# A kernel of group norm, shift and blur: ScalarE takes one tile's statistics from VectorE, and the order around three tiles changes

## The chip, the cores and the metric

The kernel runs on all 8 cores of one Trainium2 chip. The time is in device microseconds (us) of the slowest core, the median of several executions. A separate profiled execution gave the trace; its slowest core is core 6, and all rows below are of core 6 unless they say otherwise.

## The reference

The input x is 32 images of 384 channels, 64 x 64 in fp32. The channels form 48 positions of 8 channels each, and every position has its own shift (a multiple of 16 in y and x) and its own small fraction. Cut to what matters:

```python
def _gn(v, G=32, eps=1e-5):
    g = v.reshape(B_, G, C_ // G, H_, W_)
    m = jnp.mean(g, axis=(2, 3, 4), keepdims=True)
    s = jnp.var(g, axis=(2, 3, 4), keepdims=True)
    return ((g - m) / jnp.sqrt(s + eps)).reshape(v.shape)

# inside the convolution layer
out = _displace(inp, off_round)                      # shift by whole pixels, zeros from outside
kern = jnp.exp(-(dx * dx + dy * dy) / (2.0 * SIGMA ** 2))   # 3 x 3, normalised to sum 1
out = lax.conv_general_dilated(out, kern, ..., feature_group_count=C)   # each channel by itself

x = x + layer(_gn(x), offset)
```

So each group of 12 channels needs its mean and variance over the image before any of its pixels can be normalised, and the output is x plus the shifted, blurred, normalised x. The blur is separable: three taps along the rows, three down the columns.

## The kernel before, in words

Each core has 12 tiles, numbered 0 to 11. A tile is 128 partitions (two positions of 64 rows each) by 4096 fp32 pixels, 2 MB. All 12 stay in SBUF. A tile goes through these steps:

- **Load.** SyncE issues all loads in order on one queue (`load`, line 319); tile 11's waits for a semaphore, since tile 1's shifted image borrows its slot.
- **Statistics** of each partition. VectorE takes those of the tiles in `VECTOR_STATS` (`tile_stats`: 8 `bn_stats` of line 618, then `bn_aggr` and two small ones). ScalarE takes the others (`mean_pass` and `square_pass`, lines 441 and 448: two passes over the whole tile, whose sums are kept and whose results nobody reads).
- **Groups.** A group of 12 channels crosses partitions and tiles. TensorE adds means with small masks (`means(r)`, line 341) in six rounds r; VectorE makes per-partition variances of them (`spread(r)`, lines 643 to 650); TensorE adds these for one tile (`variance(t)`); ScalarE takes the root (`root(t)`, line 454); VectorE the reciprocal (`finish(t)`, line 657). Round 0 needs the statistics of tiles 0 and 1, round 1 those of 1, 2, 3, round 2 of 2, 4, 5, round 3 of 4, 5, 6, round 4 of tiles up to 9, round 5 of all.
- **Normalise and shift.** ScalarE writes the shifted, normalised pixels to a work buffer (`normalise(t)`, line 478, behind `shift_of`, line 461).
- **Blur** (`blur(t)`), mostly VectorE: two row taps (lines 703 and 709), three column taps that add into the tile itself (lines 724 and 728). The row taps of tiles 2 and 5 are TensorE's instead (`row_taps`, lines 379 to 383, in three thirds): multiplications by diagonal matrices that `make_diagonals` (line 675) makes of an identity that comes by DMA. They start once tile 1 (for tile 2) or tile 2 (for tile 5) is blurred, since they share PSUM.
- **Store.** SyncE waits until a tile is blurred and issues its store behind the loads on the same queue (line 324), in the order 0, 1, 4, 2, 3, 7, 8, 5, 9, 10, 6, 11.

Each engine runs a fixed list of calls (`run_on_plan`), written by hand, and takes them in order; a call that waits holds all behind it. With a blur, the second argument of `blur` puts small calls between its steps. `run_off_plan` is for other shifts and does not run here. Before its list, each engine runs a prologue: offsets, two exponentials on ScalarE, masks on VectorE.

Of the kernel before, what the change touches and what calls it, by code (L numbers as in the profile page):

```python
# [58 lines left out]
TENSOR_ROWS = [2, 5]  # L59
VECTOR_ROWS = [t for t in STORE_ORDER if t not in TENSOR_ROWS]  # L60

VECTOR_STATS = [0, 1, 2, 5, 9]
SCALAR_STATS = [t for t in range(TILES) if t not in VECTOR_STATS]

ROUNDS = [[3], [7], [5], [6], [1, 0], [2, 4]]
# [53 lines left out]
def norm_shift_blur(nc, x, tables, plan_row, identity, out):  # L119
# [40 lines left out]
    with ctx:  # L160
# [265 lines left out]
        def _(act):  # L426
# [17 lines left out]
            def square_pass(t):  # L444
                n = SCALAR_STATS.index(t)

                act.wait_ge(means_done, n + 1)
                nc.scalar.activation(unread[:], tiles[:, slot(t), :], ACT.Square, bias=nmean_i[:, t:t + 1],  # L448
                                     accum_out=m2_i[:, t:t + 1], saturate=False).then_inc(squares_done, 1)

            def root(t):

                act.wait_ge(var_summed, rank(t) + 1)
                nc.scalar.activation(std[:, t:t + 1], var_ps[:, 0:1], ACT.Sqrt,  # L454
                                     bias=tapsum2_eps[:, t:t + 1], scale=tapsum2[:, t:t + 1]).then_inc(std_done, 1)
# [33 lines left out]

            def run_on_plan():  # L490
                root(0)
                normalise(0)
                mean_pass(3)
                square_pass(3)
                mean_pass(4)
                square_pass(4)
                root(1)
                normalise(1)
                mean_pass(6)
                square_pass(6)  # L500
                root(2)
                normalise(2, 0)
                normalise(2, 1)
                root(4)
                normalise(4)
                mean_pass(7)
                square_pass(7)
                normalise(2, 2)
                mean_pass(8)
                square_pass(8)  # L510
                root(5)
                mean_pass(10)
                normalise(5, 0)
                normalise(5, 1)
                root(3)
                normalise(3)
                root(7)
                square_pass(10)
                normalise(7)
                root(8)  # L520
                normalise(8)
                normalise(5, 2)
                mean_pass(11)
                square_pass(11)
                for t in LAST_TILES:
                    root(t)
                    normalise(t)

            def run_off_plan():
                for t in SCALAR_STATS[:-1]:  # L530
                    mean_pass(t)
                    square_pass(t)
                for t in EARLY_TILES:
# [19 lines left out]
        def _(dve):  # L553
# [200 lines left out]
                        do(what)  # L754

            def run_on_plan():
                tile_stats(0)
                tile_stats(1)
                tile_stats(2, [0])
                spread(0)  # L760
                tile_stats(2, [1])
                finish(0)
                zero_edge(0)
                zero_edge(1)
                zero_edge(2)
                make_diagonals(2)
                blur(0, {2: [(zero_edge, 4)]})
                tile_stats(5, [0])
                spread(1)
                tile_stats(5, [1])  # L770
                finish(1)
                blur(1, {0: [(spread, 2)], 1: [(free_last_slot, 1)], 2: [(finish, 2)], 3: [(spread, 3)]})
                finish(4)
                tile_stats(9, [0])
                blur(4)
                tile_stats(9, [1])
                blur(2, {2: [(finish, 5), (zero_edge, 5), (zero_edge, 3), (zero_edge, 7), (make_diagonals, 5)],
                         3: [(spread, 4)], 4: [(finish, 3)]})
                blur(3, {0: [(finish, 7)], 1: [(zero_edge, 8)]})
# [186 lines left out]
```

## Time and profile before

| | |
|---|---|
| time, median of 3 executions | 154.71 us (154.67 to 154.85) |
| profiled execution | 154.96 us, span of its slowest core 153.1 us |
| spans of cores 0 to 7 | 151.1, 152.5, 151.9, 151.9, 153.0, 153.0, 153.1, 152.0 us |
| VectorE busy | 118.8 us, 78% of the span |
| ScalarE busy | 80.1 us, 52% |
| TensorE busy | 49.7 us, 32% |
| moved by DMA | 50.5 MB, 330 GB/s over the span |

An engine's share is a mean over the whole span. The DMA share of a stretch is the mean over the core's 16 DMA engines, so 0.5 can be eight that work and eight that rest. In the rows of the timeline the bracket at the end tells how long the engine idled before the row, and what released it.

### The profile page before, as it was taken

How to read it: one execution, taken by the hardware profiler on the slowest of the kernel's cores; microseconds unless marked ns; L12 is line 12 of the kernel's file. 1: busy time of each engine (PE TensorE's matmuls, PEld its weight loads, DVE VectorE, ACT ScalarE, POOL GpSimd, SP SyncE). 2: the span in 40 equal slices, each digit the busy share in tenths (PEclk: the TensorE clock that was granted, in tenths of full speed). 3: DMA queues.
4: the chain of work that ended last, by engine and by line, in shares of the span. 5: the costliest groups of instructions: out<-in, count | busy, mean ns of one | idle time of the engine just before them, and what ended most of it. 6: DMA issues, size and time to landing. Idle time of an engine off the chain costs nothing.

```text
span 153.1 us, 1014 instructions; the slowest of 8 cores (151.1 to 153.1 us)
## 1 busy us (share of the span) xinstructions
PE 49.7 (32%) x296; PEld 31.4 (20%) x296; DVE 118.8 (78%) x202; ACT 80.1 (52%) x72; POOL 0.2 (0%) x4
## 2 busy tenths in 40 slices
PE   0000000210022421429999913899940510000000
PEld 0000000210021421424444413555520510000000
DVE  2006899995999849999999898999999769998000
ACT  3001300006999999949999699949950334400000
POOL 0000000000000000000000000000000000000000
PEclk9999999999999999999999995569996555555555
DMA  4999999999999999999999997869999799999993
GB/s 134 261 279 318 344 338 334 332 351 338 355 351 342 334 338 347 364 334 338 330 411 402 342 342 293 342 240 434 342 338 347 291 411 342 342 338 351 349 347 135
DMA packets 3755, 50.54 MB, mean 330 GB/s; under 512 B 545, under 2 KB 674, under 8 KB 674
## 3 DMA queue, kind: packets, MB, share of 16 engines
q1 hardware_dynamic: 3456, 50.33, 93.6%
q10 hardware_dynamic: 290, 0.10, 0.3%
q8 instruction: 4, 0.07, 0.2%
q14 instruction: 5, 0.04, 0.1%
HBM read 25.27 MB, written 25.17 MB: 329 GB/s over the span
## 4 chain that ended last, share of the span: by engine, by line
DVE 56%; PE 12%; issue 9%; DMA 7%; ACT 7%; DVEq 0%; ACTq 0%
DVE tiles L728 16%; DVE pieces L618 12%; DVE tiles L724 9%; DMA work<-plan_row 7%; DVE work L703 6%; DVE work L709 5%; PE rowblur_ps L379 4%; PE rowblur_ps L383 4%; PE rowblur_ps L381 4%; ACT work L478 3%; DVE rowblur_ps L709 1%; ACT tiles L478 1%; DVE mask L603 1%; DVE mean_var L625 1%; ACT unread L441 1%
## 5 line engine op out<-in xcount | busy, mean ns | idle before, releaser
L448 ACT ACTIVATE unread<-tiles,nmean_i 128x4096 fp8e4<-128x4096 f32 x7 | 25.9, 3707 | 0.2
L441 ACT ACTIVATE unread<-tiles 128x4096 fp8e4<-128x4096 f32 x7 | 25.2, 3604 | 0.1
L618 DVE BATCH_NORM_STATS2 pieces<-tiles 128x6 f32<-128x512 f32 x40 | 24.5, 678 | 0.0
L341 PE MATMUL nmean_ps<-nmean_i,mask 128*64 128x1 f32 x112 | 8.4, 222 | 49.1 <-DVE m_i L630 31.5
L728 DVE SCALAR_TENSOR_TENSOR tiles<-work,ratio,tiles 128x1568 f32<-128x1568 f32 (+11 forms) x18 | 20.5, 1137 | 0.6
L341 PEld LDWEIGHTS nmean_ps<-nmean_i,mask 128*64 128x64 f32 x112 | 8.0, 180 | 49.9 <-DVE m_i L630 31.6
L728 DVE SCALAR_TENSOR_TENSOR tiles<-rowblur_ps,ratio,tiles 128x1472 f32<-128x1472 f32 (+7 forms) x10 | 17.4, 1749 | 0.1
L341 PE MATMUL var_ps<-var_i,mask 128*64 128x1 f32 x112 | 8.6, 244 | 26.1 <-DVE var_i L650 19.0
L454 ACT ACTIVATE std<-var_ps,tapsum_eps,tapsum 128x1 f32<-128x1 f32 x12 | 4.1, 341 | 24.6 <-PE var_ps L341 24.6
L478 ACT ACTIVATE work<-tiles,shift,scale 128x1024 f32<-128x1024 f32 (+4 forms) x15 | 16.6, 1125 | 0.4
L379 PE MATMUL rowblur_ps<-work,diagonal 128*128 128x512 f32 (+1 forms) x24 | 13.8, 660 | 1.5 <-DVE tiles L728 1.5
L703 DVE SCALAR_TENSOR_TENSOR work<-work,ratio 128x1568 f32<-128x1568 f32 (+5 forms) x9 | 10.4, 1159 | 4.2 <-ACT work L478 3.8
L341 PEld LDWEIGHTS var_ps<-var_i,mask 128*64 128x64 f32 x112 | 7.7, 210 | 27.7 <-DVE var_i L650 19.5
L383 PE MATMUL rowblur_ps<-work,diagonal 128*128 128x512 f32 (+1 forms) x24 | 12.6, 611 | 0.0
L381 PE MATMUL rowblur_ps<-work,diagonal 128*128 128x504 f32 (+1 forms) x24 | 12.4, 600 | 0.0
L709 DVE SCALAR_TENSOR_TENSOR work<-work,ratio 128x1504 f32<-128x1504 f32 (+5 forms) x9 | 10.0, 1115 | 0.2
L724 DVE TENSOR_TENSOR tiles<-work,tiles 128x1568 f32<-128x1568 f32 (+5 forms) x9 | 9.9, 1097 | 0.3
L461 ACT ACTIVATE shift<-nmean_g,scale 128x1 f32<-128x1 f32 x12 | 3.5, 293 | 12.1 <-DVE scale L657 12.1
L724 DVE TENSOR_TENSOR tiles<-rowblur_ps,tiles 128x1536 f32<-128x1536 f32 (+2 forms) x5 | 8.6, 1710 | 0.9 <-PE rowblur_ps L383 0.7
L568 DVE TENSOR_TENSOR frac<-table 128x24 f32<-128x24 f32 x1 | 0.2, 182 | 10.3 <-DMA work<-plan_row 10.3
L379 PEld LDWEIGHTS rowblur_ps<-work,diagonal 128*128 128x128 f32 x24 | 5.4, 234 | 6.3 <-issue 5.1
L381 PEld LDWEIGHTS rowblur_ps<-work,diagonal 128*128 128x128 f32 x24 | 5.2, 218 | 5.9 <-issue 4.6
(44 smaller groups left out, 34.8 us busy)
## 6 DMA issues: line engine op xcount, KB each, us to landing
tiles<-x SPq DMA_DIRECT2D x12, 2048.0 KB, 36.6
out<-tiles SPq DMA_DIRECT2D x12, 2048.0 KB, 11.2
diagonal<-identity ACTq DMA_DIRECT2D x1, 64.0 KB, 17.5
table<-tables ACTq DMA_DIRECT2D x1, 36.0 KB
work<-plan_row ACTq DMA_DIRECT2D x1, 0.6 KB
```

Of the source, the lines that this page charges most:

```text
L341: last = nc.tensor.matmul(to[HALF * h:HALF * (h + 1)], mask[:, sh, MASKS.index(groups), :], src[:, st:st + 1], start=(n == 0), stop=(n == ...
L379: nc.tensor.matmul(to[:, :, 0:seen(t)], diagonal[:, 0], by_rows(flat, 1, t)[:, y, 0:seen(t)], start=True, stop=False)
L381: nc.tensor.matmul(to[:, :, 0:cols - 1], diagonal[:, 2], by_rows(flat, 1, t)[:, y, 1:cols], start=False, stop=False)
L383: last = nc.tensor.matmul(to[:, :, 0:seen(t)], diagonal[:, 1], by_rows(flat, 0, t)[:, y, 0:seen(t)], start=False, stop=True)
L441: nc.scalar.activation(unread[:], tiles[:, slot(t), :], ACT.Identity, scale=-1.0 / HW, accum_out=nmean_i[:, t:t + 1], saturate=False).then ...
L448: nc.scalar.activation(unread[:], tiles[:, slot(t), :], ACT.Square, bias=nmean_i[:, t:t + 1], accum_out=m2_i[:, t:t + 1], saturate=False). ...
L478: nc.scalar.activation(by_rows(normed_flat(t), 1, t)[:, at:at + height, 0:W - cols], image(t)[:, first:first + height, cols:W], ACT.Identi ...
L618: nc.vector.bn_stats(pieces[:, i, :], pieces_of(t)[:, i, :]).then_inc(pieces_done, 1)
L703: nc.vector.scalar_tensor_tensor(to, left, ratio[:, 0, 2 * t:2 * t + 1], at, ALU.mult, ALU.add).then_inc(near_tap, 1)
L709: nc.vector.scalar_tensor_tensor(b, by_rows(flat, 1, t)[:, :, 1:cols], ratio[:, 1, 2 * t:2 * t + 1], b, ALU.mult, ALU.add).then_inc(rows_d ...
L724: ins = nc.vector.tensor_tensor(y, b, y, ALU.add)
L728: ins = nc.vector.scalar_tensor_tensor(y, b, ratio[:, (tap + 1) // 2, 2 * t + 1:2 * t + 2], y, ALU.mult, ALU.add)
```

## The change

ScalarE takes the statistics of tile 0, in its prologue, right behind the exponentials. On VectorE tile 0's block falls away; the zeroed edges and the diagonals stand first; `spread(0)` follows tile 1's statistics at once, and `finish(0)` stands between the halves of tile 2's; `spread(1)` comes ahead of tile 5's; tile 9's statistics, which were split around `blur(4)`, are one block behind it. On ScalarE `root(1)` and `root(2)` move between the two passes of a tile.

```diff
-VECTOR_STATS = [0, 1, 2, 5, 9]
+VECTOR_STATS = [1, 2, 5, 9]
 SCALAR_STATS = [t for t in range(TILES) if t not in VECTOR_STATS]
...
+            mean_pass(0)
+            square_pass(0)
+
...
                 mean_pass(4)
+                root(1)
                 square_pass(4)
-                root(1)
                 normalise(1)
                 mean_pass(6)
+                root(2)
                 square_pass(6)
-                root(2)
...
             def run_off_plan():
-                for t in SCALAR_STATS[:-1]:
+                for t in SCALAR_STATS[1:-1]:
...
             def run_on_plan():
-                tile_stats(0)
...
+                tile_stats(1)
+                spread(0)
+                tile_stats(2, [0])
+                finish(0)
+                tile_stats(2, [1])
                 blur(0, {2: [(zero_edge, 4)]})
+                spread(1)
                 tile_stats(5, [0])
-                spread(1)
+                finish(1)
                 tile_stats(5, [1])
-                finish(1)
...
                 finish(4)
-                tile_stats(9, [0])
                 blur(4)
-                tile_stats(9, [1])
+                tile_stats(9)
```

VectorE's list from the end of the prologue to the first row tap of tile 0 (line 703; in the changed kernel all these lines are 3 higher). Before, from the statistics of tile 1 on:

```order
L618 BN_STATS pieces<-tiles 128x6 x4
L643 COPY nmean_g<-nmean_ps 128x2
L645 TENSOR_TENSOR apart<-nmean_g,nmean_i 128x2
L648 TENSOR_TENSOR apart<-apart 128x2
L650 SCALAR_TENSOR_TENSOR var_i<-m_i,apart 128x2
L618 BN_STATS pieces<-tiles 128x6 x4
L625 BN_AGGR mean_var<-pieces 128x2
L628 TENSOR_SCALAR nmean_i<-mean_var 128x1
L630 TENSOR_SCALAR m_i<-mean_var 128x1
L657 RECIPROCAL scale<-std 128x1
```

And in the changed kernel, from the end of tile 1's statistics on:

```order
L631 TENSOR_SCALAR nmean_i<-mean_var 128x1
L633 TENSOR_SCALAR m_i<-mean_var 128x1
L646 COPY nmean_g<-nmean_ps 128x2
L648 TENSOR_TENSOR apart<-nmean_g,nmean_i 128x2
L651 TENSOR_TENSOR apart<-apart 128x2
L653 SCALAR_TENSOR_TENSOR var_i<-m_i,apart 128x2
L621 BN_STATS pieces<-tiles 128x6 x4
L660 RECIPROCAL scale<-std 128x1
L621 BN_STATS pieces<-tiles 128x6 x4
L628 BN_AGGR mean_var<-pieces 128x2
```

The copy from PSUM (first row of `spread(0)`) no longer has four `bn_stats` between it and the statistics whose sum it waits for; the reciprocal of `finish(0)` has a half of tile 2's statistics ahead of it and a half behind.

VectorE's list between the end of tile 1's blur and tile 2's first column tap. Before:

```order
L657 RECIPROCAL scale<-std 128x1
L618 BN_STATS pieces<-tiles 128x6 x4
L703 SCALAR_TENSOR_TENSOR work<-work,ratio 128x1568
L709 SCALAR_TENSOR_TENSOR work<-work,ratio 128x32x47
L724 TENSOR_TENSOR tiles<-work,tiles 128x32x49
L728 SCALAR_TENSOR_TENSOR tiles<-work,ratio,tiles 128x32x49
L728 SCALAR_TENSOR_TENSOR tiles<-work,ratio,tiles 128x31x49
L618 BN_STATS pieces<-tiles 128x6 x4
L625 BN_AGGR mean_var<-pieces 128x2
```

Now:

```order
L660 RECIPROCAL scale<-std 128x1
L706 SCALAR_TENSOR_TENSOR work<-work,ratio 128x1568
L712 SCALAR_TENSOR_TENSOR work<-work,ratio 128x32x47
L727 TENSOR_TENSOR tiles<-work,tiles 128x32x49
L731 SCALAR_TENSOR_TENSOR tiles<-work,ratio,tiles 128x32x49
L731 SCALAR_TENSOR_TENSOR tiles<-work,ratio,tiles 128x31x49
L621 BN_STATS pieces<-tiles 128x6 x8
L628 BN_AGGR mean_var<-pieces 128x2
```

The first row tap of tile 4 stands directly behind the reciprocal that ScalarE's normalising of tile 4 waits for.

ScalarE's list behind the passes of tile 3, as the difference (its lines are 3 higher too; 441 and 448 are not). `std` is the root, `shift` what a normalising starts with:

```order
 L441 ACTIVATE unread,nmean_i<-tiles 128x4096
+L457 ACTIVATE std<-var_ps,tapsum_eps,tapsum 128x1
 L448 ACTIVATE unread,m_i<-tiles,nmean_i 128x4096
-L454 ACTIVATE std<-var_ps,tapsum_eps,tapsum 128x1
-L461 ACTIVATE shift<-nmean_g,scale 128x1
-L478 ACTIVATE tiles<-tiles,shift,scale 128x32x64
+L464 ACTIVATE shift<-nmean_g,scale 128x1
+L481 ACTIVATE tiles<-tiles,shift,scale 128x32x64
```

The root of tile 1 has moved ahead of the second pass over tile 4.

## Rows read from the trace of the kernel before

**Rows 1.** The page, part 2: mean DMA share, 40 slices of 3.83 us, tenths.

```profile
DMA  4999999999999999999999997869999799999993
```

**Rows 2.** Stretches, core 6: PE, PEld, DVE, ACT, POOL busy, PEclk, DMA share, GB/s.

```profile
94.00:104.00 10.00, 8.47 (x34) 5.44 (x35) 9.59 (x12) 7.42 (x11) 0.00 (x0) 0.60 0.72 295
104.00:117.00 13.00, 8.55 (x51) 5.00 (x50) 12.61 (x17) 9.08 (x6) 0.00 (x0) 0.95 1.00 361
117.00:123.00 6.00, 2.21 (x28) 2.01 (x28) 4.83 (x11) 1.52 (x4) 0.00 (x0) 0.50 0.81 319
125.00:147.00 22.00, 0.60 (x8) 0.55 (x8) 15.27 (x17) 3.73 (x7) 0.00 (x0) 0.50 1.02 350
```

**Rows 3.** The same stretches for core 1: the one of the first gap.

```profile
94.00:104.00 10.00, 8.76 (x36) 5.46 (x36) 9.73 (x12) 7.64 (x10) 0.00 (x0) 0.66 0.80 321
```

**Rows 4.** Stretches of 1 us, core 6.

```profile
95.00:96.00 1.00, 0.09 (x2) 0.00 (x0) 1.00 (x2) 1.00 (x2) 0.00 (x0) 0.50 0.12 49
102.00:103.00 1.00, 1.00 (x4) 0.60 (x4) 0.90 (x2) 0.00 (x0) 0.00 (x0) 1.00 0.04 16
```

**Rows 5.** Timeline of SyncE: start, duration; issues of tiles 2, 3, 5.

```profile
96.02 0.33 SPq L324 DMA_DIRECT2D out<-tiles  x1
...
102.45 0.33 SPq L324 DMA_DIRECT2D out<-tiles  x1
...
120.56 0.33 SPq L324 DMA_DIRECT2D out<-tiles  x1
```

**Rows 6.** Timeline of VectorE: start, duration, operation, idle time before and releaser.

```profile
18.54 4.84 DVE L618 BATCH_NORM_STATS2 pieces<-tiles 128x6 f32<-128x512 f32 x8
...
23.96 4.83 DVE L618 BATCH_NORM_STATS2 pieces<-tiles 128x6 f32<-128x512 f32 x8
...
37.64 1.85 DVE L703 SCALAR_TENSOR_TENSOR work<-work,ratio 128x1568 f32<-128x1568 f32 x1 [1.58 <-ACT work L478]
...
46.78 2.47 DVE L618 BATCH_NORM_STATS2 pieces<-tiles 128x6 f32<-128x512 f32 x4
...
55.60 2.36 DVE L703 SCALAR_TENSOR_TENSOR rowblur_ps<-tiles,ratio 128x2048 f32<-128x2048 f32 x1 [2.49 <-ACT tiles L478]
...
68.52 2.45 DVE L618 BATCH_NORM_STATS2 pieces<-tiles 128x6 f32<-128x512 f32 x4
...
87.32 1.76 DVE L724 TENSOR_TENSOR tiles<-rowblur_ps,tiles 128x1536 f32<-128x1536 f32 x1 [0.73 <-PE rowblur_ps L383]
...
114.31 1.38 DVE L724 TENSOR_TENSOR tiles<-rowblur_ps,tiles 128x1176 f32<-128x1176 f32 x1
```

**Rows 7.** The tile `diagonal`: ns min/median/max, first and last start; DMA from issue to landing.

```profile
L675 DVE TENSOR_SCALAR diagonal<-diagonal,ratio x4: 251/274/282, 35.6 to 89.3; 128x128 f32<-128x128 f32 x4
L430 ACTq DMA_DIRECT2D diagonal<-identity x1: 357/357/357, 1.7 to 1.7; - x1
...
DMA to landing us min/median/max: 17.5/17.5/17.5
```

**Rows 8.** Timeline of TensorE: sums of round 0, first and late row taps.

```profile
29.50 1.23 PE L341 MATMUL nmean_ps<-nmean_i,mask 128*64 128x1 f32 x14 [29.50 <-DVE m_i L630]
...
68.68 2.05 PE L379 MATMUL rowblur_ps<-work,diagonal 128*128 128x512 f32 x2 [1.48 <-DVE tiles L728]
...
99.79 1.51 PE L383 MATMUL rowblur_ps<-work,diagonal 128*128 128x392 f32 x2
...
104.78 0.82 PE L383 MATMUL rowblur_ps<-work,diagonal 128*128 128x392 f32 x2
```

**Rows 9.** Timeline of ScalarE: passes over tiles 3 and 4; shift of tile 1; normalising tile 4.

```profile
37.51 3.60 ACT L441 ACTIVATE unread<-tiles 128x4096 fp8e4<-128x4096 f32 x1
...
45.13 3.62 ACT L441 ACTIVATE unread<-tiles 128x4096 fp8e4<-128x4096 f32 x1
...
53.14 0.29 ACT L461 ACTIVATE shift<-nmean_g,scale 128x1 f32<-128x1 f32 x1 [0.23 <-DVE scale L657]
...
68.97 1.67 ACT L478 ACTIVATE work<-tiles,shift,scale 128x1536 f32<-128x1536 f32 x1
```

More of the change, by code:

```diff
@@ L756, in run_on_plan @@
             def run_on_plan():
-                tile_stats(0)
[L758 to L762, printed above, removed]
                 zero_edge(0)
```

## The prediction

> **What bounds the kernel now.** I read the DMA row of the page first. It stands at 9 from the second slice to the last but one, with one weak stretch, slices 25 to 27 (92 to 103 us), and one weak slice, the 32nd (119 to 122 us) [rows 1]. So the bound is the traffic: 12 loads and 12 stores on one queue, and time is won only where the DMA engines rest. The stretches say how much. Core 6 moves 361 and 350 GB/s where nothing is missing, but 295 from 94 to 104 us and 319 from 117 to 123 us [rows 2]; from 95 to 96 us the share is 0.12, from 102 to 103 us 0.04 [rows 4]. SyncE's timeline tells why: tile 2's store is issued at 96.02, tile 3's at 102.45, tile 5's at 120.56 [rows 5], each when its blur ends, with the queue empty by then. After the last of these, VectorE is ahead of the queue and stays so. VectorE matters, then, only until those three issues. Its timeline up to 96 us has three larger idle gaps: 1.58 us before tile 0's row tap and 2.49 before tile 1's, both ended by ScalarE's normalising, and 0.73 before the last third of tile 2, ended by TensorE [rows 6].
>
> **VectorE, up to tile 0's blur.** A block of statistics takes 23.96 - 18.54 = 5.42 us with its small operations [rows 6]; that much work goes. The prologue ends at 18.5. Three memsets follow (0.2 us), and then the diagonals wait for the identity: issued at 1.7, landed 17.5 later, at 19.2 [rows 7]; two of 0.27 us, start to start 0.2, bring it to 19.7. Before, both stood under the 1.58 us wait, so this exposes about 1.2 us. Tile 1's statistics then run from 19.7 to 25.1. Now `spread(0)` waits openly for TensorE's sums, 1.23 us [rows 8], which four `bn_stats` had covered: about 1.3 us with the hand-over. It ends near 27.1 (0.65 us). Half of tile 2's statistics is 2.4 us, the other half with its aggregate 3.0. The first half covers TensorE's variance and the root (about 1.1 us), the second ScalarE's shift and normalising: 0.33 + 1.67 us for the same shape [rows 9], 2.1 with the hand-over, against 3.0. So tile 0's row tap starts at about 27.1 + 2.4 + 0.1 + 3.0 = 32.7, against 37.64: 4.9 earlier.
>
> **ScalarE in its prologue.** A pair of passes costs 45.13 - 37.51 = 7.6 us [rows 9]. From 13.8, when the exponentials are done, it ends at 21.4, and ScalarE has nothing until the first root, near 28. The table load of the square root (1.28 us) then comes at 21.5 in place of 16.4 and is still covered. This part costs nothing; it would have to be 3 us late to matter. The passes could begin late only if tile 0 had not landed.
>
> **Up to tile 1's blur.** Tile 0's blur is 46.78 - 37.64 = 9.14 us [rows 6], so it ends at 41.8. ScalarE, free at 31.9, runs tile 3's passes to 39.5, so the sums of round 1 are there: `spread(1)` goes to 42.5. Then VectorE needs tile 5. Loads come 2.097 MB apart at about 335 GB/s, 6.3 us each, and the last of them ends near 79, by which tile 5 lands at about 41 and its slowest engine up to 2 us later: a wait of 0 to 1, I take 0.6. ScalarE: mean of tile 4 to 43.3, root at 43.6 (variance of round 1 after 42.5 + 1.1), square to 47.7, then shift and normalise. From shift to row tap it was 55.60 - 53.14 = 2.46 [rows 6, 9]: row tap at 50.2. VectorE ends tile 5's statistics at about 48.9 and idles 1.3 (it was 2.49). Gain 5.4. The blur of tile 1 is unchanged, 68.52 - 55.60 = 12.9 us, if the sums for its three small calls are there; round 3 needs tile 6's square, which ends 50.2 + 3.7 + 0.3 + 3.9 = 58.1, and `spread(3)` is due at 60.2. It ends at 63.1.
>
> **Tiles 4, 9 and 2.** The block that stood at 68.52 [rows 6] covered ScalarE's normalising of tile 4; now VectorE idles those 0.33 + 1.67 + 0.2 = 2.2 us. That is the largest cost of the change. Tile 4's blur runs 65.3 to 74.5, tile 9's statistics to 79.9. TensorE's row taps of tile 2 started when tile 1 was blurred, at 68.68, and ended at 87.28; started at 63.3 they end at 81.9. VectorE reaches the last third at 79.9 + 3.5 = 83.4, past TensorE, so the 0.73 goes. 83.4 against 87.32 is 3.9 earlier. Behind it nothing changes order, so the stores of tiles 2, 3 and 5 are issued at about 92.1, 98.6 and 116.7. Checked as a balance: 5.42 of work less; idle before 1.58 + 2.49 + 0.73 = 4.8, idle now 0.5 + 1.3 + 0.6 + 1.3 + 2.2 = 5.9; together 4.3 earlier, within 0.4 of the walk through the list.
>
> **What the queue makes of it.** Store 4 leaves the engines at 95 to 96 [rows 4]. A store of 2.097 MB at 350 GB/s is 6.0 us, so a queue without gaps needs tile 2 by about 94, tile 3 by 100, tile 5 by 118, with 1 us from issue to first data. All three are met, by 1.3 us or more; from there more speed on VectorE brings nothing. What is saved is the missing traffic. Against 355 GB/s core 6 misses 60 x 10 / 355 = 1.7 us in the first gap and 36 x 6 / 355 = 0.6 in the second, together 2.3. Against 350, the rate of the last stretch, it is 1.6 + 0.5, less 0.4 for the 13 us at 361 that would fall to 350: 1.7. Core 1, whose span is 152.5, misses least of the long ones: 321 in the first gap [rows 3], 0.8 to 1.0, and 0.4 in the second, so it would end at 151.1 to 151.7; core 6 at 150.8 to 151.4. The slowest core then spans about 151.3, 1.8 less. The profiled execution took 154.96 with a span of 153.1, and it lies 0.25 above the median 154.71. So: 154.96 - 1.8 = 153.2 by the profile, 152.9 as median.
>
> The rates near 355 are this kernel's own. The Trainium skill (HBM Reference, Specifications (TRN2)) says that two cores share a memory of about 716 GB/s, 358 each, and that one core alone draws more. The rows of the full stretches agree, 350 and 361. By that rule a pause on one core is partly refilled by its neighbour's faster stream; if all of it were, nothing would be won, and that is what the next rival says by rows.
>
> **Rivals.**
> *The rate falls when nobody pauses.* The 361 GB/s between the gaps may owe something to neighbours that pause. If the whole way from 94 us ran at 344, core 6 would win 49 x 10 / 344 - 17 x 13 / 344 - 6 x 25 / 344 + 25 x 6 / 344 = 0.8 us: 153.9. For it: 350 in the last stretch against 361. Against it: in the last stretch no core pauses, and it is 350 all the same on core 6. Chance 0.14.
> *The gap is hidden.* The end belongs to the slowest of 16 DMA engines. At 95 to 96 us two still work (0.12 of 16), and perhaps one at 102 to 103 [rows 4]. If such a straggler sets the end, it never rested, and nothing is won: 154.7. Against it: a straggler would have to be the same engine through nine transfers. 0.08.
> *VectorE's lead is lost on the way.* If tile 5 lands later, a root comes too late between the passes and holds ScalarE, or the sums of round 0 take longer, the 3.9 us shrink. From there to 2.6 it costs nothing; only below 1 is nearly all gone, 154.5. 0.05. That a root between passes does not bring VectorE forward at all, since ScalarE finishes the square first, is already in the sum.
> *Slower: TensorE's clock.* In tile 5's row taps a pair of multiplications takes 1.51 us at a granted clock of 0.5 and 0.82 at 1.0 [rows 8], 0.69 more. The clock stood at 0.5 for some 10 us after the long row taps of tile 2, and about 5 us of tile 5's fell into it. If all 18 pairs did, they would take 18 x 0.66 + 18 x 0.69 = 24.3 us from about 93: end at 117.3. VectorE wants the last third at 114.31 - 3.9 = 110.4 [rows 6], so tile 5's store would go out at 116.7 + 6.9 = 123.6, 3 us later than before: 157.7. It decides once they end later than 114.3. Against it: before, the clock came back within 5 us of their start, and both starts move together. 0.03, and 0.03 for anything else on that side.
>
> **How the numbers follow.** Forecast 0.67, with 152.2 to 153.6 as its own range. Two executions of this kernel can be told apart from about 0.2%, 0.3 us. Faster: 0.67 + 0.12 of the lower rate + 0.02 = 0.81. Same: 0.02 + 0.07 + 0.04 = 0.13. Slower: 0.06. The range takes in the forecast and the lower rate to 154.4, and at the low end a full 2.3 us on every core with a little more, 152.1.
>
> **What would show it.** In the changed profile: tile 0's row tap near 32.7, tile 1's near 50.2, tile 4's near 65.3 with about 2 us idle ended by ScalarE, no wait for TensorE in tile 2's last third; store of tile 2 issued near 92.1, of tile 5 near 116.7; a DMA row of nines from the second slice to the end, and 350 GB/s or more from 94 to 123 us. Gaps gone but under 348 GB/s would be the first rival; gaps gone and the same end the second; gaps still there the third. If tile 2's store is issued after 94, my sum for VectorE is wrong.

## The result, and the profile after

| | before | after |
|---|---|---|
| median | 154.71 us | 155.17 us |
| lowest and highest | 154.33 to 155.04 (12 runs) | 154.40 to 155.60 (12 runs) |
| ratio, 95% interval | | 1.0029, 1.0016 to 1.0041 |
| profiled execution | 154.96 us | 155.16 us |
| its span, slowest core | 153.1 us | 153.4 us |

The changed kernel is 0.3% slower, a difference at the edge of what can be told and yet outside it. Timed a second time it came out at 1.0021 (1.0000 to 1.0042). The prediction was 152.9 us with a range of 152.1 to 154.4: the time lies above the range, and on the side that had 6 chances in 100.

The page of the changed kernel, core 1: mean DMA share in 40 slices, tenths, and the rate.

```profile
DMA  4999999999999999999999999999999999999980
GB/s 112 274 297 321 331 338 346 325 344 333 329 346 342 350 346 325 363 346 338 350 404 402 346 359 338 355 363 348 338 346 363 355 346 338 353 338 348 346 306 38
```

Both weak places of [rows 1] are gone: nines from the second slice to the 38th. The stretches say the same. Core 6 of the changed kernel (busy time of PE, PEld, DVE, ACT and POOL, granted clock, DMA share, GB/s), to be held against [rows 2]:

```profile
94.00:104.00 10.00, 10.00 (x31) 5.66 (x30) 9.54 (x12) 7.65 (x11) 0.00 (x0) 0.96 1.03 357
94.00:147.00 53.00, 15.17 (x97) 9.77 (x95) 38.12 (x52) 17.18 (x24) 0.00 (x0) 0.63 1.01 348
```

So the change did what it was forecast to do, on VectorE, on ScalarE and at the issues of the stores. VectorE of the changed kernel, core 1 (start, duration, operation, idle time before it and what ended it), beside [rows 6]:

```profile
19.39 0.48 DVE L678 TENSOR_SCALAR diagonal<-diagonal,ratio 128x128 f32<-128x128 f32 x2 [0.24 <-DMA diagonal<-identity]
...
26.70 0.16 DVE L646 COPY nmean_g<-nmean_ps 128x2 f32<-128x2 f32 x1 [1.42 <-PE nmean_ps L341]
...
33.11 1.85 DVE L706 SCALAR_TENSOR_TENSOR work<-work,ratio 128x1568 f32<-128x1568 f32 x1
...
44.17 2.47 DVE L621 BATCH_NORM_STATS2 pieces<-tiles 128x6 f32<-128x512 f32 x4 [1.19 <-DMA tiles<-x]
...
50.51 2.36 DVE L706 SCALAR_TENSOR_TENSOR rowblur_ps<-tiles,ratio 128x2048 f32<-128x2048 f32 x1 [0.78 <-ACT tiles L481]
...
65.56 1.85 DVE L706 SCALAR_TENSOR_TENSOR work<-work,ratio 128x1568 f32<-128x1568 f32 x1 [2.06 <-ACT work L481]
...
83.57 1.75 DVE L727 TENSOR_TENSOR tiles<-rowblur_ps,tiles 128x1536 f32<-128x1536 f32 x1
```

ScalarE's prologue on the same core: the two passes over tile 0, the table load behind them, and the first root, which waits.

```profile
13.99 3.60 ACT L441 ACTIVATE unread<-tiles 128x4096 fp8e4<-128x4096 f32 x1
...
21.54 1.28 ACT L457 ACT_TABLE_LOAD   x1
28.43 0.35 ACT L457 ACTIVATE std<-var_ps,tapsum_eps,tapsum 128x1 f32<-128x1 f32 x1 [5.60 <-PE var_ps L341]
```

And SyncE's issues on the same core of the stores of tile 2 and, in the second row, of tile 5 and the store behind it (rows that follow at once are told together):

```profile
91.80 0.33 SPq L324 DMA_DIRECT2D out<-tiles  x1
...
116.34 3.94 SPq L324 DMA_DIRECT2D out<-tiles  x2
```

[rows 5] are of core 6. On core 1 the kernel before issues these two stores at 95.41 and 119.95, so both are 3.6 us earlier there; on the mean of the eight cores they are 4.0 us earlier (95.25 to 91.29, and 119.79 to 115.83). Every pause of the queue is closed, and the kernel ends no earlier. Where did the closed pauses go? To the last microseconds. Core 3 of the changed kernel, in stretches of 1 us:

```profile
147.00:148.00 1.00, 0.00 (x0) 0.00 (x0) 0.00 (x0) 0.00 (x0) 0.00 (x0) 0.50 0.86 328
148.00:149.00 1.00, 0.00 (x0) 0.00 (x0) 0.00 (x0) 0.00 (x0) 0.00 (x0) 0.50 0.55 229
149.00:150.00 1.00, 0.00 (x0) 0.00 (x0) 0.00 (x0) 0.00 (x0) 0.00 (x0) 0.50 0.46 197
150.00:151.00 1.00, 0.00 (x0) 0.00 (x0) 0.00 (x0) 0.00 (x0) 0.00 (x0) 0.50 0.12 49
```

Core 3 of the kernel before, whose spans are 0.6 us apart from it (151.9 and 152.5):

```profile
147.00:148.00 1.00, 0.00 (x0) 0.00 (x0) 0.00 (x0) 0.00 (x0) 0.00 (x0) 0.50 1.25 426
148.00:149.00 1.00, 0.00 (x0) 0.00 (x0) 0.00 (x0) 0.00 (x0) 0.00 (x0) 0.50 0.91 319
149.00:150.00 1.00, 0.00 (x0) 0.00 (x0) 0.00 (x0) 0.00 (x0) 0.00 (x0) 0.50 0.16 49
150.00:151.00 1.00, 0.00 (x0) 0.00 (x0) 0.00 (x0) 0.00 (x0) 0.00 (x0) 0.50 0.12 49
```

Before, nearly all DMA engines stop within a microsecond or so, and two go on to 151 us. After, they stop one by one over four microseconds: most have done their part early, and the last go on alone. The core is done when the last is done.

How much did the pauses miss to begin with? Core 6 before, 94 to 147 us:

```profile
94.00:147.00 53.00, 19.83 (x120) 13.01 (x120) 43.45 (x58) 22.46 (x28) 0.00 (x0) 0.63 0.93 340
```

At 340 against 348 GB/s it misses 8 x 53 / 348 = 1.2 us. Over the eight cores the same stretch has 344.1 GB/s before and 348.0 after on the mean, which is (348.0 - 344.1) x 53 / 348 = 0.6 us, although 0.06 of the mean share (0.945 against 1.009), or 3.4 us of 53, was idle. The bytes missing are far fewer than the idle time suggests, since the stretch between the pauses runs faster than the same stretch without pauses. [rows 2] has 361 GB/s for core 6 from 104 to 117 us; in the changed kernel it is

```profile
104.00:117.00 13.00, 4.54 (x60) 3.56 (x58) 11.76 (x20) 5.08 (x6) 0.00 (x0) 0.67 0.99 346
```

at the same share of busy DMA engines. On the mean of the eight cores it is 362 GB/s before and 350 after.

### The profile page after: what moved, and what is told of

Its sections match the earlier page's. It is cut to its first block, busy times and chain, and to the rows that moved or that the text cites. A ratio compares the mean times of both kernels' runs of the same rounds, so it can differ in the third digit from the quotient of the medians.

```text
span 153.4 us, 1006 instructions; the slowest of 8 cores (150.7 to 153.4 us)
## 1 busy us (share of the span) xinstructions
PE 48.2 (31%) x296; PEld 30.9 (20%) x296; DVE 113.5 (74%) x191; ACT 87.6 (57%) x76; POOL 0.2 (0%) x4
## 4 chain that ended last, share of the span: by engine, by line
DVE 48%; DMA 26%; issue 8%; ACT 3%; PE 3%; SPq 2%; DVEq 0%
DMA tiles<-x 26%; DVE tiles L731 18%; DVE tiles L727 9%; DVE pieces L621 6%; DVE work L706 6%; DVE work L712 5%; PE nmean_ps L341 2%; ACT work L481 2%; SPq L319 2%; ACT shift L464 1%; DVE scale L660 1%; DVE mean_var L628 0%; DVE apart L651 0%; DVE apart L648 0%; DVE var_i L653 0%
## 5 line engine op out<-in xcount | busy, mean ns | idle before, releaser
L448 ACT ACTIVATE unread<-tiles,nmean_i 128x4096 fp8e4<-128x4096 f32 x8 | 29.6, 3705 | 0.2
L441 ACT ACTIVATE unread<-tiles 128x4096 fp8e4<-128x4096 f32 x8 | 28.8, 3605 | 0.2
L621 DVE BATCH_NORM_STATS2 pieces<-tiles 128x6 f32<-128x512 f32 x32 | 19.5, 678 | 1.2 <-DMA tiles<-x 1.2
L379 PE MATMUL rowblur_ps<-work,diagonal 128*128 128x512 f32 (+1 forms) x24 | 13.2, 633 | 1.5 <-DVE tiles L731 1.5
L383 PE MATMUL rowblur_ps<-work,diagonal 128*128 128x512 f32 (+1 forms) x24 | 11.7, 572 | 0.0
```

Source lines behind the costliest of these rows:

```text
L379: nc.tensor.matmul(to[:, :, 0:seen(t)], diagonal[:, 0], by_rows(flat, 1, t)[:, y, 0:seen(t)], start=True, stop=False)
L383: last = nc.tensor.matmul(to[:, :, 0:seen(t)], diagonal[:, 1], by_rows(flat, 0, t)[:, y, 0:seen(t)], start=False, stop=True)
L441: nc.scalar.activation(unread[:], tiles[:, slot(t), :], ACT.Identity, scale=-1.0 / HW, accum_out=nmean_i[:, t:t + 1], saturate=False).then ...
L621: nc.vector.bn_stats(pieces[:, i, :], pieces_of(t)[:, i, :]).then_inc(pieces_done, 1)
```

## The experiments

Two theories to begin with. *Theory D, the laggards* (in the expectations of the first runs it goes under theory A): each transfer is split over 16 DMA engines, every engine has the same amount to move, and the slowest ends the kernel. A pause of the queue is an idle time of the engines that are ahead; the laggards use it to catch up. *Rivals*: the queue without pauses moves data more slowly (the cores hinder each other, or the busier compute engines do), or something new in the changed order costs time. The runs were made in groups, and ratios are to the kernel before, timed in the same group on the same chip. The last two groups fell on chips on which every kernel is about 1% slower (the kernel before 156.6 and 156.1 us), so across groups only ratios are compared. The ratio is not exactly that of the two medians; it can differ from it by 0.2%.

### The pauses put back by hand

```diff
             def store(t):
...
                 wait_blurred(sp, t)
+                if t == 2:
+                    sp.wait_ge(col_taps, 11)
+                if t == 3:
+                    wait_blurred(sp, 7)
+                if t == 5:
+                    sp.wait_ge(shifted, rank(10) + 1)
```

> The changed kernel, with SyncE holding three stores to about the times of before: tile 2's until the first column tap of tile 3 (about 95.7 us), tile 3's until tile 7 is blurred (102.2), tile 5's until the shift of tile 10 (120.3). All engines work as in the changed kernel. Theory A (the end is set by the slowest of the 16 DMA engines, which never rested; a pause lets it catch up with the others and costs nothing): the DMA row has its weak slices again and the time goes back to that of before, ratio 1.000 +- 0.0015. Theory B (ScalarE's extra passes or the new order on the engines cost the 0.46 us, and the stores' times are without effect): ratio 1.003 as in the changed kernel. My forecast's theory (missing traffic is lost time): ratio above 1.008, as the three pauses of 2.3 us are put on top.

Measured: 154.72 us, 0.9999 (0.9985 to 1.0013). On core 1 SyncE issues tile 2's store at 96.09, and the pauses are back in the page:

```profile
DMA  4999999999999999999999996759999699999993
```

With VectorE 4 us ahead and idle engines in the queue, the time is that of the kernel before, and 0.3% below the 1.0029 of the changed kernel, which was timed in another group. VectorE's lead is worth nothing, and closing the pauses gained nothing.

### Loads and stores alone

All work of TensorE, VectorE and ScalarE is left out, and the output is the input.

```diff
             for t in STORE_ORDER:
-                store(t)
+                sp.wait_ge(loaded[t], 16)
+                sp.dma_start(out[t], tiles[:, slot(t), :]).then_inc(stored[t], 16)
```

> Transfers alone: the same 12 loads and 12 stores on the same queue in the same order, a store waiting only for its own tile's load; all compute is left out, so the output is x. Theory A (the queue's own length is the floor, and both kernels are at it): 154.5 to 155.6, ratio 0.999 to 1.006. If compute slows the transfers or their gaps cost time: below 154, down to 152.9 as I forecast for a queue without gaps.

Measured: 153.17 us, 0.9922 (0.9892 to 0.9953). Theory A, which had 154.5 to 155.6 for the copy, missed: the queue's own length is shorter than either kernel, and the time is in the range for "below 154". Still, only 1.5 us stood above the copy before the change, so of the predicted 1.8 us not all was there to be had. A copy would have told so ahead of any sum.

### A longer pause

```diff
             def store(t):
...
                 wait_blurred(sp, t)
+                if t == 2:
+                    wait_rows(sp, 3)
```

This is the kernel before, with tile 2's store held until tile 3's row taps.

> The kernel before, with the store of tile 2 held until the row taps of tile 3 are done, from 96.0 to 98.6 us. Theory A: a pause is free only as long as the slowest engine's lag (1.5 to 2 us at that point) and whatever it delays is at the median engine; at 98.6 all 16 wait, so tile 8 lands near 122.2 in place of 120.3, tile 5's store is behind it, and the end moves by 1 to 1.7 us: ratio 1.006 to 1.011. A theory in which pauses are given back entirely by a faster rate afterwards: ratio 1.000.

Measured: 157.12 us, 1.0144 (1.0116 to 1.0172): 2.4 us more. The size was missed, since theory A had 0.6 to 1.1%. Tile 2's store is issued 2.1 us later, on core 1 (97.50 for 95.41) as on the mean of the eight cores (97.37 for 95.25). On core 1 the queue now stands wholly still for a while:

```profile
96.00:97.00 1.00, 1.00 (x2) 0.68 (x3) 1.00 (x3) 1.00 (x1) 0.00 (x0) 0.50 0.07 16
97.00:98.00 1.00, 1.00 (x3) 0.39 (x3) 0.94 (x3) 1.00 (x1) 0.00 (x0) 0.50 0.00 0
98.00:99.00 1.00, 1.00 (x3) 0.66 (x2) 0.96 (x2) 0.97 (x4) 0.00 (x0) 0.50 1.04 442
```

So pauses aren't free by nature. What is added once the last engine has nothing left, a share of 0.00 here, is paid for. The 2.1 us cost 2.4, about their whole length, where theory A had some of it hidden behind the last engines; what the rest is was not found.

### More lead for VectorE

```diff
-                count = HW // PIECE
+                count = HW // PIECE // 2
```

The statistics of tiles 1, 2, 5 and 9 are taken from half of the image, some 2.4 us less of VectorE each.

> The changed kernel with VectorE taking the statistics of tiles 1, 2, 5 and 9 from the first half of each image only (4 of 8 bn_stats each, so the normalisation of some groups is off): 9.7 us less work for VectorE, tile 2's store issued some 3 to 7 us before the 91.8 of the changed kernel. Theory A: more lead buys nothing, ratio 1.002 to 1.004 against before, as the changed kernel. If VectorE's lead mattered in any way, the ratio falls below 1.000; if earlier stores themselves slow the traffic further, above 1.005.

Measured: 154.71 us, 1.0008 (0.9986 to 1.0030). On core 1 tile 2's store goes out at 87.91 us, and the DMA row is the changed kernel's, without a weak slice. Theory A, which had 1.002 to 1.004, missed, though the interval reaches into it. More lead buys nothing against the kernel before. But this kernel has no pauses either, and it is level with the held stores that were timed beside it (154.71 and 154.72 us), which speaks against a cost of closed pauses.

### Without the code for other shifts

The kernel takes a branch by a flag on three engines; here the branch and the code that doesn't run are left out.

```diff
-            off_plan = dve.value_load(flag[0:1, 0:1], min_val=0, max_val=1)
-            with dve.If(off_plan < 1):
-                run_on_plan()
-            with dve.Else():
-                taps_taken[0] = 0
-                run_off_plan()
+            run_on_plan()
```

> The changed kernel without its branch for other shifts: TensorE, ScalarE and VectorE run their list straight through, no flag is read and nothing lies behind the list. Theory D (packets that load code, 0.3 to 1.1 us each on one DMA engine, put that engine behind; in the changed kernel some six of them fall after 120 us, two of 16 KB at 126 and 133, and no pause lets the engine catch up): the late packets go, the last engine of store 11 comes 0.5 to 1.5 us earlier, ratio 0.992 to 0.999 against before. Theory E (the engines' own traffic in SBUF slows the transfers, by the 2 us between the copy and the changed kernel): ratio 1.003 as in the changed kernel.

Measured: 153.92 us, 0.9955 (0.9938 to 0.9972), 0.7% below the changed kernel. The queues of its page (packets, MB, share of 16 engines), first of the changed kernel:

```profile
q8 instruction: 4, 0.07, 0.2%
q14 instruction: 6, 0.05, 0.1%
```

Then without the branch:

```profile
q8 instruction: 2, 0.03, 0.1%
q14 instruction: 3, 0.02, 0.1%
```

Five packets per core fewer. These load code: they are some 16 KB on q8 and 8 KB on q14, and the trace has 0.3 to 1.4 us for each in the changed kernel. By theory D each puts the one engine that carries it behind the fifteen others. They can't be told by their share of the traffic, 0.3% in all.

### A copy under load, and a copy with code

Two runs took the copy and added one thing each. In the first ScalarE and VectorE read whole tiles all the time (37 and 26 passes); in the second they run 450 and 650 instructions on one column, which move no data to speak of but are code that must be loaded.

> The transfers alone (copy, output x), with ScalarE reading whole tiles and VectorE adding whole tiles nearly without pause, in 63 more instructions, so hardly any code is loaded. Theory E: the time rises from the copy's 153.17 to that of the changed kernel, 154.7 to 155.3. Theory D: it stays at 153.0 to 153.5, ratio near 0.992.

Measured: 158.48 us, 1.0243. The design was poor: ScalarE's own 37 passes last until 156 us, and the time is theirs.

```profile
L335 ACT ACTIVATE unread<-tiles 128x4096 fp8e4<-128x4096 f32 x37 | 133.8, 3617 | 1.8
```

The page still answers the question. The traffic is over before the passes are, in a span of 156.1 us:

```profile
DMA  4999999999999999999999999999999999999800
```

The last two slices of 3.9 us are as good as empty, so the transfers on this core are nearly over at 148 us. On the mean of the eight cores the last data has landed at 150.2 us, against 150.0 in the copy. ScalarE and VectorE at work don't slow them.

> The transfers alone (copy, output x), with 450 instructions of ScalarE and 650 of VectorE on single columns, one after the other: nearly no data traffic, but code is loaded all along. Theory D: 154 to 155.5, with packets of the instruction queues beside the transfers. Theory E: 153.0 to 153.5.

Measured: 155.05 us, 1.0016 (0.9997 to 1.0036), 1.9 us above the copy by the medians and 0.9% by the ratios, with nine code packets per core that the copy does not have:

```profile
q14 instruction: 9, 0.07, 0.2%
```

0.07 MB of code, 0.14% of 50.5 MB, goes with about 1% of the time. That it falls on single engines is part of it: on the mean of the eight cores the last data lands 1.4 us later than in the copy (151.48 for 150.04), but the median part of the last store lands 0.8 us later too (149.43 for 148.59). Why that is so was not found.

> The changed kernel once more, on the same chip as the others of this group: ratio 1.001 to 1.005 by every theory.

Measured: 155.02 us, 1.0021 (1.0000 to 1.0042).

### The jump at the start in place of the end

```diff
-            with dve.If(off_plan < 1):
-                run_on_plan()
+            with dve.If(off_plan > 0):
+                run_off_plan()
             with dve.Else():
                 taps_taken[0] = 0
-                run_off_plan()
+                run_on_plan()
```

> The changed kernel with the two blocks of its branch in the other order on TensorE, ScalarE and VectorE, so that the code for other shifts stands ahead of the code that runs and the engines jump over it at the start, at about 20 us, and not at the end. Theory (single DMA engines are put behind by packets that load code, and the end goes by the slowest of the 16): the code packets after 106 us go, as in the run without the branch, and most of its gain stays: a ratio of 0.994 to 0.999 of the kernel before, 153.8 to 154.6 us. Rival (the loss is in the rate at which the queue moves data, not in code packets): 1.001 to 1.004. Third case (the jump at the start costs VectorE more than the 4 us by which it runs ahead): 1.000 or above, with VectorE's row taps later than 33.1 and 50.5 us.

Measured: 156.75 us, 1.0139 (1.0117 to 1.0162). The theory missed, and the third case came. VectorE, core 1:

```profile
24.80 0.09 DVE L668 MEMSET work<- 128x33 f32 x1 [6.90 <-issue]
```

It stands still for 6.9 us, more than its lead of 4. Three code packets of this core start between 22.1 and 23.7 us, so it most likely waits for the code behind the jump. On the mean of the eight cores tile 2's store is issued at 96.7 us, later than in the kernel before. The same with held stores, and with the kernel before:

> The same order of blocks, and the queue's pauses put back by hand as in the run with held stores. Theory: the pauses give laggards time to catch up and cost nothing while laggards decide; with fewer code packets late there is less to catch up, so the pauses are worth nothing or cost up to 1 us: 0.994 to 1.001. Rival (pauses themselves are what makes a kernel end early): below the run without the pauses by 0.2% or more.

Measured: 159.79 us, 1.0336 (1.0313 to 1.0360), 3.0 us above the run without held stores. But the held stores wait for steps of VectorE and ScalarE that are late themselves: tile 2's goes out at 100.8 us on the mean of the cores, 4 us later than without holding, where it went at 95.1 in the first run with held stores. So this is no pause like that of the kernel before but a far longer one, and it is paid for like the longer pause above.

> The kernel before with the blocks of its branch in the other order. Theory: the late code packets go as in the changed kernel so treated, but VectorE has no lead to cover the jump at its start, so whatever the jump costs there (0 to 2 us) reaches the gaps of the transfers: 0.996 to 1.004, and never below the kernel before without the branch by more than 0.1%. If it equals the changed kernel so treated, the change is worth nothing in either order.

Measured: 161.20 us, 1.0425 (1.0404 to 1.0445); its VectorE idles 5.49 us at the jump. Both expectations on these two failed; the second had put the jump at 0 to 2 us. They are worth one thing: where VectorE comes late by 5 us or more, its lead does count, and the changed order ends 4.5 us earlier (156.75 against 161.20). The change protects against a late VectorE that this kernel doesn't have.

### The kernel before without the branch

> The kernel before without the branch and the code for other shifts, as was done with the changed one (0.9955). If late code packets cost both kernels alike, the kernel before gains the same 0.7%: 0.993. By the theory its pauses hide most of what the packets cost, so it gains less: 0.995 to 0.999, and the changed kernel without the branch stands level with it or below it. The first outcome would say that the change is worth nothing even without the packets.

Measured: 153.42 us, 0.9925 (0.9900 to 0.9950). This felled a part of my theory. I had taken it that the pauses hide what the code packets cost, and that they explain the 0.3%. The kernel before gains 0.75% from their absence and the changed one gained 0.7%, in another group: code costs both alike and tells nothing of their difference. The difference of 0.3% remains. The end of core 3 is sharp:

```profile
148.00:149.00 1.00, 0.00 (x0) 0.00 (x0) 0.00 (x0) 0.00 (x0) 0.00 (x0) 0.50 0.98 344
149.00:150.00 1.00, 0.00 (x0) 0.00 (x0) 0.00 (x0) 0.00 (x0) 0.00 (x0) 0.50 0.73 295
150.00:151.00 1.00, 0.00 (x0) 0.00 (x0) 0.00 (x0) 0.00 (x0) 0.00 (x0) 0.50 0.01 0
```

And it is at the ratio of the copy (0.9922), pauses and all.

### Do the pauses make the 0.3%?

The held stores once more, now without the branch; then both kernels without the branch, timed beside it.

> The changed kernel without the branch and the code for other shifts, and with the stores of tiles 2, 3 and 5 held back to where the kernel before issues them. Theory P (the pauses are what the kernel before has over the changed one): it comes level with the kernel before without the branch, 0.9925, and below the changed kernel without the branch in this call by 0.2 to 0.4%. Rival V (something else in the changed order, on ScalarE or VectorE, costs the 0.3%): it stays level with the changed kernel without the branch, 0.9955, or is above it.

Measured: 0.9963 (0.9938 to 0.9989), 156.15 us against 156.64.

> The changed kernel without the branch once more, for the comparison inside one call. Theory P: 0.9955 again, within 0.002.

Measured: 0.9986 (0.9961 to 1.0011), 156.79 us. The size relative to the kernel before was missed by 0.003 on this slower chip.

> The kernel before without the branch once more. Theory P: 0.9925 again within 0.002, and below the changed kernel without the branch by 0.2 to 0.4%. If the two come out level, the difference found before was one of calls, and nothing of the change is left beside the code packets.

Measured: 0.9946 (0.9923 to 0.9970), 155.81 us. Of the three kernels without the branch, the two with pauses are below the one without, by 0.23% and 0.40% (by the medians 0.6 and 1.0 us). Only the first of these differs from it in the pauses alone; the second has the old order as well.

### A copy with pauses

The copy again, output equal to input; ScalarE's chain of passes is only a clock by which SyncE issues three stores.

```diff
+PASSES = [4096] * 20 + [3020] + [4096] + [3130] + [4096] * 4 + [3900]
+HELD = {2: 21, 3: 23, 5: 28}
...
             for t in STORE_ORDER:
+                if t in HELD:
+                    sp.wait_ge(means_done, HELD[t])
                 sp.wait_ge(loaded[t], 16)
```

> Loads and stores alone, as in the copy (0.9922), but SyncE issues the stores of tiles 2, 3 and 5 only when a chain of ScalarE's passes lets it, at about 96.0, 102.5 and 120.6 us, where the kernel before issues them. The output is the input. Theory P: the pauses cost the slowest engines nothing, 0.990 to 0.994. The prediction's own sum (traffic missing at full rate is time lost): 1.7 to 2.3 us more than the copy, 1.003 to 1.007.

Measured: 154.93 us, 0.9875 (0.9841 to 0.9910), lower than either theory had it, but without the plain copy beside it. So both were timed side by side:

> Loads and stores alone, without pauses, beside the same with pauses in one call. The copy was at 0.9922 of the kernel before; on a chip where all is 1.2% slower the copy with pauses was at 0.9875. Theory P (pauses cost the slowest engines nothing or help them): the plain copy is level with the copy with pauses or above it by up to 0.4%. The prediction's own sum: below it by 1.0% or more.

Measured: 154.82 us, 0.9913 (0.9876 to 0.9950).

> Loads and stores alone, with the stores of tiles 2, 3 and 5 held to about 96.0, 102.5 and 120.6 us; the output is the input. Theory P: level with the plain copy of this call, or below it by up to 0.4%. The prediction's own sum: above it by 1.1 to 1.5%.

Measured: 154.37 us, 0.9877 (0.9846 to 0.9907). The pauses are there, and on core 3 of this copy the stretch of the first pause reads

```profile
94.00:104.00 10.00, 9.90 (x4) 0.00 (x0) 1.00 0.80 321
...
148.00:149.00 1.00, 0.00 (x0) 0.00 (x0) 1.00 1.21 426
149.00:150.00 1.00, 0.00 (x0) 0.00 (x0) 1.00 0.86 311
150.00:151.00 1.00, 0.00 (x0) 0.00 (x0) 1.00 0.62 262
151.00:152.00 1.00, 0.00 (x0) 0.00 (x0) 1.00 0.00 0
```

against the copy without pauses, same core (columns: POOL busy, granted clock, share, GB/s):

```profile
94.00:104.00 10.00, 0.00 (x0) 1.00 1.02 357
...
148.00:149.00 1.00, 0.00 (x0) 1.00 0.76 295
149.00:150.00 1.00, 0.00 (x0) 1.00 0.62 262
150.00:151.00 1.00, 0.00 (x0) 1.00 0.15 66
151.00:152.00 1.00, 0.00 (x0) 1.00 0.08 33
```

By the prediction's sum, (357 - 321) x 10 / 357 = 1.0 us is lost in the first pause alone. The end shows nothing of it: the paused copy is 0.45 us shorter. The two intervals overlap, so that it is shorter isn't shown by these ratios; that it isn't 1.0% longer is.

## Why the prediction was wrong

**VectorE.** The steps held: tile 0's row tap 32.7 forecast, 33.1 measured; tile 1's 50.2 and 50.5; tile 4's 65.3 and 65.6, with 2.06 us idle for ScalarE where 2.2 stood; no wait in the last third of tile 2, at 83.6 for 83.4. TensorE's sums cost 1.42 for 1.23, tile 5 came 1.2 us late where 0.6 was taken, and the idle time before tile 1's row tap was 0.78 for 1.3. These are rows of core 1, while the forecast went from rows of core 6, where all of them stand 1.3 us earlier (31.8 for tile 0's row tap).

**ScalarE.** Passes, table load and roots are where they were put, and the first root waited 5.6 us, so the prologue had room.

**The issues of the stores.** 91.8 and 116.3 on core 1 for 92.1 and 116.7 (90.5 and 115.0 on core 6). All pauses closed, as forecast.

**TensorE's clock, the slower rival.** Not what happened. Tile 5's store went out at 116.3, and in the stretch from 94 to 104 us core 6 had a granted clock of 0.96, where it had 0.60 before [rows 2]: TensorE was busy for all 10.00 us of it, and for 8.47 before.

**The rate.** 357 GB/s on core 6 and 351 on core 1 from 94 to 104, and 348 over the whole 53 us. The first rival had 344 for it, and its condition, under 348, was not met. Its direction was right, though: with nobody pausing, the 361 of core 6 from 104 to 117 us fell to 346.

**What the queue makes of it: here it failed**, at the sentence "What is saved is the missing traffic", which put 1.7 to 2.3 us on it. Two things were wrong in it, one of size and one of kind.

Of size: the sum counted the weak stretches against 350 to 355 GB/s and took too little off for the strong row between them: the 361 fell to 346, not to 350. Counted over the whole way, the mean core had 0.6 us of traffic missing, core 6, from which I calculated, 1.2.

Of kind: the engines that stood still in the pauses were those that were ahead, and the end does not go by them. The prediction named the case as its second rival, the gap that is hidden since "the end belongs to the slowest of 16 DMA engines", and gave it 0.08, with the argument that a straggler "would have to be the same engine through nine transfers". That argument was the mistake: a lag, once there, is carried from transfer to transfer. The traces show it. They keep 16 landing records for each load and each store, as many as there are DMA engines. The time from the first to the last of the 16 is the lag of the slowest part behind the fastest. Means over the eight cores of one profiled execution each, in us:

| | lag, store of tile 1 | of tile 3 | of tile 6 | of tile 11 (the last) | tile 11: median record | last record |
|---|---|---|---|---|---|---|
| kernel before | 4.0 | 1.8 | 2.0 | 1.3 | 150.8 | 151.9 |
| changed, stores held | 3.6 | 1.4 | 2.0 | 1.4 | 150.7 | 151.7 |
| changed kernel | 3.4 | 3.6 | 4.6 | 3.5 | 149.7 | 151.5 |
| the same, second profile | 3.2 | 4.0 | 5.0 | 4.0 | 149.6 | 151.8 |
| changed, more lead | 3.7 | 3.9 | 5.1 | 4.0 | 149.6 | 151.8 |
| copy without pauses | 3.5 | 3.6 | 3.8 | 3.2 | 149.9 | 151.6 |
| copy with pauses | 3.6 | 0.5 | 0.8 | 0.5 | 151.2 | 151.5 |

The store of tile 1 lies ahead of the first pause, that of tile 3 behind the second. Without pauses the lag stays through all nine stores from tile 2's to the end. With pauses the parts that are ahead wait for the next store, and the lag falls by half or more. So closing the pauses brings the median record forward by 1.1 us and the last one, on which the core waits, by 0.3 and 0.1. In the copy the pauses put the median back by 1.3 us and the last not at all. The traffic that the prediction counted was really missing, but it was missing where it wasn't needed. The records don't say which engine a part belongs to, so whether the slowest is the same engine all the way isn't shown. The rows that told it stood ahead of the prediction: 0.12 of 16 engines busy in [rows 4], two that weren't resting.

The Trainium skill (DMA: Bandwidth & Descriptors, Queues, rings and completion order) says that each engine has a ring of its own for each queue and takes turns between its rings packet by packet. By that a code packet on q8 or q14 delays the data of the engine that carries it. The lag fits it: between the stores of tiles 3 and 6 it grows by 1.0 us in the changed kernel, where code packets fall, and by 0.2 in the copy, which has none there. No run shows it engine by engine.

**What the 0.3% is.** Timed side by side, the version without pauses is above the one with them each time but one, the swapped order with its far longer pause left aside. Changed kernel and kernel before: 1.0029 and 1.0021 to 1. Without the branch: 0.9986 against 0.9963 with held stores and 0.9946 for the kernel before. The copies: 0.9913 against 0.9877. The exception is the run with more lead: it has no pauses and is level with the held stores beside it (154.71 and 154.72 us). Only two of these pairs differ in the pauses alone, 0.9986 with 0.9963 and the copies, and some share a run. So that closing the pauses gains nothing is shown; that it costs 0.2 to 0.4% is likely and no more. The landing records give no reason for a cost, as the last one is no later on the mean core in the changed kernel. What makes the slowest core late stays open.

The prediction had also drawn on the Trainium skill (HBM Reference, Specifications (TRN2)), by which two cores share a memory, at about 358 GB/s each when both stream, and one core alone gets more. The rate between the pauses, 362 GB/s on the mean core where the changed kernel has 350, would fit that, but no run here paused one core alone.

No version that keeps the code for other shifts beat the kernel before. Without it the kernel before takes 0.9925, the best that was measured with the right output, but such a kernel serves one set of shifts only.

## What to carry to other kernels

Where transfers fill the span, time a copy of the same traffic first: it says how much there is to win, here 1.5 us of 154.7, and costs one run. A pause in the mean share of 16 DMA engines is lost time only for what exceeds the lag of the slowest, so look at whether the end is sharp or tapers before putting a price on it: a sharp end behind pauses can mean that they hid a lag, and here closing them turned it into a taper. Better still, look at when the parts of one transfer land, the first and the last. And bytes are no measure of what code packets cost.

## What the runs showed of the hardware that was not expected

- The 16 parts of a 2 MB transfer land 2 us apart in the first load and 3 to 4 us apart by the first stores. In a queue that never pauses they stay 3 to 5 us apart to the end; two short pauses bring them to 1.8 us in the kernel before and to 0.5 in the copy.
- A copy of 50.4 MB beside which 0.07 MB of code was loaded took 155.05 us for 153.17; leaving out branch code that never runs shortened two kernels by 0.7%.
- Code ahead of the code that runs is dearer than code behind it: VectorE stood still for 6.9 us and 5.5 us at the jump over it, which cost 1.7 us in the changed kernel and 6.5 in the kernel before.
- Between two pauses, from 104 to 117 us, the mean core moved 362 GB/s, without pauses 350, at the same share of busy engines. Rows of 1 us swing much further, from 262 to 524 GB/s, and are no measure of a rate.
- A pause made 2.1 us longer, until all engines stood still, cost 2.4 us.
